# Far keys gathered as fp32 rows by one one-hot matmul and turned by a rank table

**Profiler page.** One profiled execution on the slowest core, in us unless ns is written; L12 is line 12 of the kernel. 1 busy time (PEld: TensorE's weight loads), 2 busy tenths in 40 slices (PEclk: granted clock), 3 DMA queues, 4 the chain that ended last, 5 costly groups with the idle time before them and its releaser, 6 DMA issues. The chain is left out here.

```text
span 1184.1 us, 23070 instructions
## 1 busy us (share of the span) xinstructions
PE 965.1 (81%) x8624; PEld 563.3 (48%) x8624; DVE 802.6 (68%) x1627; ACT 657.0 (55%) x1676; POOL 269.7 (23%) x198
## 2 busy tenths in 40 slices
PE   3788979688688987878769897978976889796895
PEld 2253452467335344356633534436762353534673
DVE  3645879498453697859827289786973539885985
ACT  1365557466436565747544656565663654674674
POOL 0322640000042372000103247000102307500000
PEclk9999989899689999889979998898978999987997
DMA  8010000774001010167301001037620100016650
GB/s 295 1 32 9 19 21 33 126 125 72 9 9 25 9 24 20 53 131 124 47 8 28 6 10 24 20 93 126 110 26 7 32 1 19 16 32 141 116 82 8
DMA packets 236477, 61.91 MB, mean 52 GB/s; under 512 B 221152, under 2 KB 231904, under 8 KB 236000
## 3 DMA queue, kind: packets, MB, share of 16 engines
q1 hardware_dynamic: 236352, 60.28, 25.2%
HBM read 45.45 MB, written 7.47 MB: 45 GB/s over the span
## 5 line engine op out<-in xcount | busy, mean ns | idle before, releaser
L2037 DVE TENSOR_REDUCE xnT<-PS 32x64 f32<-32x192 f32 x256 | 90.8, 355 | 35.8 <-ACT V L1914 32.6
L1663 PE MATMUL PS<-onehot,CX 128*96 128x512 bf16 x320 | 87.5, 407 | 32.4 <-DVE onehot L2012 28.5
L1898 ACT ACTIVATE KC<-PS 96x1024 bf16<-96x1024 f32 x64 | 65.0, 1016 | 59.0 <-PE PS L1663 58.9
L800 ACT ACTIVATE S<-PS,nmax 128x128 f32<-128x128 f32 x256 | 89.9, 396 | 13.1 <-DVE nmax L1036 13.1
L1883 POOL TENSOR_TENSOR SC<-SC,jrec 128x1280 f32<-128x1280 f32 x12 | 28.9, 2409 | 289.9 <-DVE jrec L2069 289.9
L1673 PE MATMUL PS<-onehot,XR 128*96 128x128 bf16 x1280 | 86.9, 225 | 1.1 <-DVE KR L2020 1.0
L1673 PEld LDWEIGHTS PS<-onehot,XR 128*96 128x96 bf16 x1280 | 80.6, 128 | 10.6 <-DVE KR L2020 7.4
L788 ACT ACTIVATE sq<-PS 128x512 f32<-128x512 f32 x64 | 38.1, 595 | 81.1 <-PE PS L448 60.5
L715 POOL TENSOR_TENSOR S<-S,rrec 128x1024 f32<-128x1024 f32 x32 | 60.7, 1896 | 78.3 <-DVE rrec L1041 78.2
L1701 PE MATMUL PS<-q3c,KC 96*128 96x128 bf16 x512 | 62.8, 227 | 14.7 <-DVE xnT L2037 11.7
L447 PE MATMUL PS<-hT,wts 128*128 128x512 f32 x128 | 70.3, 632 | 5.1 <-ACT hT L778 4.0
(11 more groups left out here) (246 smaller groups left out, 2278.2 us busy)
## 6 DMA issues: line engine op xcount, KB each, us to landing
q3c<-q_scratch SPq DMA_DIRECT2D x96, 96.0 KB, 3.3
q3r<-q_scratch SPq DMA_DIRECT2D x96, 96.0 KB, 3.7
idxb<-idx_scratch SPq DMA_DIRECT2D x32, 256.0 KB, 3.7
xn<-idx_scratch SPq DMA_DIRECT2D x32, 256.0 KB, 4.5
v<-v SPq DMA_DIRECT2D x56, 128.0 KB, 2.3
q_scratch<-q3s SPq DMA_DIRECT2D x16, 384.0 KB, 2.8
consts<-consts_dram SPq DMA_DIRECT2D x1, 2691.5 KB, 9.0
wts<-weights_dram SPq DMA_DIRECT2D x1, 2560.0 KB, 20.0
```

The lines of the kernel that those rows point to most:

```text
L800: last = op(S[:, i, h, :], reg[:, h // 4, (h % 4) * P:(h % 4 + 1) * P], ACT.Exp, bias=nmax[:, i, h:h + 1], accum_out=rsum[:, i, h:h + 1])
L1663: last = mm(k.Z[0:96, e, :], k.CX[:, j, :], onehot[:, n % 2, j, e * 512:(e + 1) * 512], start=(j == 0), stop=(j == i))
L1898: op(KC[:, i % 2, :, :].rearrange("p t (g r) -> p t g r", g=GR)[:, :, :, q * RB:(q + 1) * RB], k.Z[0:96, :, :].rearrange("p a (r g t) -> p ...
L2037: last = ve.tensor_reduce(SN[32 * g:32 * g + 32, :, 8 * o:8 * o + 8].rearrange("p h t -> p t h"), part, AX.X, ALU.add)
```

**Old kernel.**

| | us |
|---|---|
| time, median of 3 | 1181.49 (1178.93 to 1184.9) |
| span of the profiled execution | 1184.1 |
| PE busy | 965.1 |
| DVE busy | 802.6 |
| ACT busy | 657.0 |
| POOL busy | 269.7 |
| DVE score reductions, line 2037, 256 in all | 90.8 |
| DVE one-hots, line 2012, the first of their two buffers, 80 in all | 46.2 |
| mean granted TensorE clock | 0.922 |

**Computes.**

```python
c_kv = x @ W_dkv                                  # 32 wide
I = einsum(relu(q_i . k_i), idx_w)                # index scores; the last 64 tokens always count
_, idx = top_k(I, 96)                             # 64 local + 32 far tokens for each query
key_c = (c_kv @ W_uk)[idx];  value = (c_kv @ W_uv)[idx]
query_r = pope(c_q @ W_qr, position angles)       # 8 heads x 32
key_r = pope((x @ W_kr)[idx], angles of the rank in the list, 0..95)   # one head of 32
# pope(x): softplus(x) = (a, b);  (a cos - b sin, a sin + b cos)
scores = (query_c . key_c + query_r . key_r) * scale
s = softmax(scores) @ value @ W_out
```

**Change tried.** The key rows `G` of a token are kept once as fp32: softplus of its rope key, the same with halves swapped, and its latent values (3 x 32 columns). A unit is now 32 tokens with all their 32 ranks. One fp32 one-hot matmul per half and source tile gathers the unit's rows; the gathered 96 x 1024 block is multiplied by a table of the rank's cosine and sine, by VectorE straight from PSUM for even units, by a ScalarE copy and a GpSimd product for odd ones. One fp32 matmul for each token scores its 32 keys against 8 query columns and, by 32 columns of an identity, hands out the values. The rank turns and all bf16 splits leave `bridge`; queries go from SBUF to SBUF by 18 transfers.

```diff
 # project
+                    mm(k.Wb[:, 96 * i:96 * i + 96]..., k.xnT[:, i * P + WIN:i * P + WIN + P], k.gather_w, start=True, stop=True)
+            def gathered_magnitude(): ... ACT.Abs     # then Exp, Ln, and on DVE max + add: softplus of G
-            for g in range(GR):
-                sp.dma_start(k.scratch.rearrange("r (i g t) -> g r i t", g=GR, t=32)[g], k.idx_h[32 * g:32 * g + 32, :, :])
+            for i in range(TILES):
+                sp.dma_start(k.picks[tile(i), :], k.idx_h[:, i, :]).then_inc(a.far_idx_stored, 16)
 # bridge
-            turn(m); take_off(m, 0); take_off(m, 1)          # m = 0..7, and 24 rank_part on ACT and DVE
-            rope_hi, rope_rest, rope_mid, rope_lo, content_hi, content_rest, content_mid, content_lo, group_content
+            def move_rope(c):
+                sp.wait_ge(a.qa_ready, c + 1)
+                for hh in range(GR):
+                    for row in (0, 32):
+                        sp.dma_start(k.QS[row:row + 32, GR * c + hh, :], qa[32 * hh:32 * hh + 32, c, :])
+            def move_content(): ...                          # 2 transfers
 # attend, TensorE
-                    for j in range(i + 1):
-                        last = mm(k.Z[0:96, e, :], k.CX[:, j, :], onehot[:, n % 2, j, e * 512:(e + 1) * 512],
-                for r in range(RB):
-                    for j in range(i + 1):
-                        last = mm(k.Y[0:96, r // 4, (r % 4) * P:(r % 4 + 1) * P], k.XR[:, j, q * RB + r, :],
-                                  onehot[:, n % 2, j, r * P:(r + 1) * P], start=(j == 0), stop=(j == i))
+                    tiles = range(i + 1) if e or not i else range(i)
+                    for j in tiles:
+                        last = mm(reg[0:96, e, :], k.G[:, j, :], onehot[:, n % 2, j, e * 512:(e + 1) * 512],
+                                  start=(j == 0), stop=(j == tiles[-1]))
-                    mm(out, KC[:, i % 2, t, :], q3c[:, :, GR * t:GR * t + GR], start=True, stop=False)
-                    last = mm(out[:, 0:96], KR[:, i % 2, t, :], q3r[:, :, GR * t:GR * t + GR], start=False, stop=True)
+                for u in range(8):
+                    for g in range(GR):
+                        t = 8 * g + u
+                        last = mm(reg[32 * g:32 * g + 32, u, :], keys[:, t, :], QX[:, n % OCT, t, :], start=True, stop=True)
 # attend, GpSimd
+            def place_queries(n): ...                        # a copy of 96 x 256, once a unit
+            def turn_keys(n):                                # odd units
+                nc.gpsimd.tensor_tensor(keys, keys, k.rank_tab.unsqueeze(1).broadcast_to([96, UT, FAR]), ALU.mult)
 # attend, ScalarE: copy_keys(n) of odd units for 25 keep_content and keep_rope
 # attend, VectorE
-    onehot = sb("onehot", [P, 2, TILES, RB * P], BF)
+    onehot = sb("onehot", [P, 2, TILES, UT * FAR])           # fp32
+                    cols = slice(512, 1024) if i and j == i else slice(0, 1024)
+                ve.tensor_tensor(keys, reg[0:96, :, :]..., k.rank_tab..., ALU.mult).then_inc(a.kf_even, 1)   # even units
-                for g in range(GR):
-                    last = ve.tensor_reduce(SN[32 * g:32 * g + 32, :, 8 * o:8 * o + 8]..., part, AX.X, ALU.add)
+                ve.tensor_copy(SN[:, :, 8 * o:8 * o + 8]..., reg[:, :, 0:HEADS]).then_inc(a.far_ready, 1)
```

More of the change, by code:

```diff
@@ L37 @@
 NEG = -1.0e30
-RB = 8
 GR = P // 32
@@ L140, in constants @@
     put("negpi", -np.pi)
[L142 to L153, removed]
+    ang = (WIN + np.arange(FAR))[None, :] * theta[np.arange(32) % HALF][:, None]
+    flip = np.where(np.arange(32) < HALF, -1.0, 1.0)[:, None]
+    rot = np.zeros((3 * 32, r.n), np.float32)
+    rot[0:32, r.at["rank_c"][0]:r.at["rank_c"][1]] = np.cos(ang)
+    rot[0:32, r.at["rank_s"][0]:r.at["rank_s"][1]] = -np.sin(ang)
+    rot[32:64, r.at["rank_c"][0]:r.at["rank_c"][1]] = np.sin(ang) * flip
+    rot[32:64, r.at["rank_s"][0]:r.at["rank_s"][1]] = np.cos(ang) * flip
+    rot[64:96, r.at["rank_c"][0]:r.at["rank_c"][1]] = 1.0
     return a, rot
@@ L235, in __init__ @@
         self.ckvs_ready = sem("ckvs_ready")
[L236 to L239, removed]
+        self.gk_abs = sem("gk_abs")
+        self.gk_exp = sem("gk_exp")
+        self.gk_log = sem("gk_log")
+        self.gk_soft = sem("gk_soft")
         self.pool_prod = sem("pool_prod")
@@ L426, in latent_windows @@
                 for i in range(TILES):
[L427 to L430, removed]
+                    mm(k.Wb[:, 96 * i:96 * i + 96].rearrange("p (a d) -> p a d", d=32),
+                       k.xnT[:, i * P + WIN:i * P + WIN + P], k.gather_w, start=True, stop=True)
+                for i in range(TILES):
+                    last = mm(k.Wb[:, 96 * TILES + 32 * i:96 * TILES + 32 * i + 32], k.xnT[:, i * P:i * P + P],
+                              W("dkv4", 0, CKV), start=True, stop=True)
                 last.then_inc(rW.full, 1)
@@ L659, in _ @@
                         sp.dma_start(v[half(0), 0, i + 1, :], v[half(1), 1, i, :]).then_inc(a.v_shifted, 16)
-            sp.wait_ge(a.far_idx_ready, 1)
-            for g in range(GR):
-                sp.dma_start(k.scratch.rearrange("r (i g t) -> g r i t", g=GR, t=32)[g],
-                             k.idx_h[32 * g:32 * g + 32, :, :]).then_inc(a.far_idx_stored, 16)
-            sp.wait_ge(a.far_idx_stored, 16 * GR)
+            for i in range(TILES):
+                if i < TILES - 1:
+                    sp.wait_ge(a.far_idx_kept, i + 1)
+                else:
+                    sp.wait_ge(a.far_idx_ready, 1)
+                sp.dma_start(k.picks[tile(i), :], k.idx_h[:, i, :]).then_inc(a.far_idx_stored, 16)
+            sp.wait_ge(a.far_idx_stored, 16 * TILES)
         @block.gpsimd
@@ L1214, in bridge @@
     hnb, glb, hidb, x2b = sb("hnb", [P, L]), sb("glb", [P, 2, L]), sb("hidb", [P, 3, L]), sb("x2b", [P, L])
-    qcT, qa = sb("qcT", [P, 2, L]), sb("qa", [P, 2, L])
+    qa = sb("qa", [P, 2, L])
     soft, prod, prodb = sb("soft", [P, 2, 2, L]), sb("prod", [P, 2, L]), sb("prodb", [P, 2, L])
-    q3s = sb("q3s", [P, 2, 2, 3, L], BF)
-    rX, rY, rZ, rW, rU = (Region(full) for full in a.latents_full)
-    rX1 = Region(a.odd_full)
+    _, rY, rZ, rW, rU = (Region(full) for full in a.latents_full)
     last_layer = LAYERS - 1
-    CONTENT, ROPED = 0, 1
     def tile(i):
         return slice(i * P, (i + 1) * P)
[L1226 to L1230, removed]
     def content_bank(c):
         return ((7, rU), (6, rW))[c]
[L1235 to L1244, removed]
     with nc.Block() as block:
@@ L1249, in _ @@
             mm = nc.tensor.matmul
[L1251 to L1264, removed]
             def rope_queries(c):
@@ L1635, in attend, with far_bank, gathered, copied @@
     o_sb = k.soft_kr[:, 1, 0:2 * D].rearrange("p (n d) -> p n d", n=2)
-    rX, rY, rZ, rW, _ = (Region(full) for full in a.attend_full)
+    rX0, rY, rZ, rW, _ = (Region(full) for full in a.attend_full)
+    rX1 = Region(a.odd_full)
     def octet_out(qd):
         return k.Wb[32 * qd:32 * qd + CKV, 0:256]
-    def quad_region(i, o):
-        if i < TILES - 1:
-            return k.X, rX
-        return (k.Y, rY) if o % 2 == 0 else (k.Z, rZ)
+    def far_bank(n):
+        return (k.X[:, n % 2, 0:8 * NQ].rearrange("p (t c) -> p t c", c=NQ), (rX0, rX1)[n % 2])
+    def gathered(n):
+        return ((k.Y, rY), (k.Z, rZ))[n % 2]
+    def copied(n):
+        return (a.kf_even, a.far_copied)[n % 2], n // 2 + 1
+    def keys_of(n):
+        return KF[:, n % OCT, :, :], ((a.kf_even, a.kf_odd)[n % 2], n // 2 + 1)
+    def far_read(waiter, n):
+        if n >= 0:
+            r = far_bank(n)[1]
+            waiter.wait_ge(r.full, r.nth(f"fs{n}"))
     def tile(i):
@@ L1654, in _, with gather @@
             mm = nc.tensor.matmul
-            def gather_content(n):
-                i = n // QTR
+            def gather(n):
+                i = n // OCT
+                reg, r = gathered(n)
                 pe.wait_ge(a.onehot_ready, n + 1)
-                rZ.start(pe, f"gc{n}", a.kc_ready, n + 1)
+                r.start(pe, f"g{n}", *copied(n))
                 for e in range(2):
-                    for j in range(i + 1):
-                        last = mm(k.Z[0:96, e, :], k.CX[:, j, :], onehot[:, n % 2, j, e * 512:(e + 1) * 512],
-                                  start=(j == 0), stop=(j == i))
-                last.then_inc(rZ.full, 1)
@@ L1667, in gather_rope @@
-            def gather_rope(n):
-                i, q = n // QTR, n % QTR
-                rY.start(pe, f"gr{n}", a.kr_far_ready, n + 1)
-                for r in range(RB):
-                    for j in range(i + 1):
-                        last = mm(k.Y[0:96, r // 4, (r % 4) * P:(r % 4 + 1) * P], k.XR[:, j, q * RB + r, :],
-                                  onehot[:, n % 2, j, r * P:(r + 1) * P], start=(j == 0), stop=(j == i))
-                last.then_inc(rY.full, 1)
-            def local_scores(i):
-                rX.start(pe, f"ls{i}", a.lmasked, i + 1)
-                for h in range(HEADS):
```

(298 more changed lines are left out.)

403 lines of the change are left out of this document (125 added, 278 removed).

**Forecast.** The prediction took TensorE and VectorE to share the limit; per batch, attend 13 us longer less 10 saved in project and bridge gave 3 to 4, about 15 in four: 1196 us, range 1155 to 1230.

**After the run.** Slower: a run takes 18.8% more time than it did.

The changed kernel takes 1406.15 us (median of 4 runs, 1405.22 to 1407.6) against 1182.58 for the kernel before in the runs beside it: ratio 1.1881, interval 1.1837 to 1.1925. The prediction was 1196, with a range of 1155 to 1230.

What follows compares the result with a forecast made beforehand.

Steps and rivals of the forecast that it cites:

- that the kernel would give idle time back: In attend: lighter VectorE score taking and vanished query loads offset part of 25 us more TensorE work, leaving 13 us longer.
- the gather at 58 us a batch: In attend: 68 fp32 gather matmuls per batch, 0.86 us each in two passes, 58 us.
- 22 us a batch were reckoned for it: In attend: the new fp32 gather takes 58 us a batch, against about 36 us for the old bf16 matmuls.
- 2 and 8 were forecast: Per batch: perhaps 2 us saved at project's end by one-piece index store, 8 in bridge by dropped turns and splits.
- 1.0 was estimated: In attend: new score matmuls, 32 a unit, take about 1.0 us against 0.8 for old scores, 3 us more.
- The rival named then: In attend: TensorE waited for VectorE's reductions, new work fills the waits; attend +4 us, time 1157 us; chance of faster 0.29.

**Why the prediction was wrong.**

**The main cause.** The changed kernel lost the time to two things of about equal size: waits of TensorE that the order of work on VectorE and ScalarE makes, and the fp32 gather, whose matmuls cost 0.86 us at full clock where bf16 ones cost 0.22. With only the order of a few steps on those two engines changed, so that each does what frees a bank or feeds TensorE before it waits for the next gathered keys, the new kernel took 1265.25 us, 1.072 of before, where it had 1.188: 0.116, or 137 us of 1182.58. With the gather in bf16 as well, 1136.95 us, 0.964 of before: another 0.109, 129 us (that run also rounds keys and values to bf16 and has narrower one-hots). What is left of the change is a gain of 0.036, 43 us. -43 + 129 + 137 = +223, the measured loss. By the intervals of the ratios each share is uncertain by some 10 us. The shares also depend on which is undone first: the bf16 gather alone came to 1.046, so that the order is worth 0.082 with a bf16 gather, and the gather 0.142 in the changed kernel's own order. With only one of them undone the kernel stayed slower than before (1.072 and 1.046); only with both undone was it faster.

**The failed step: that the kernel would give idle time back.** The prediction counted 25 us more of TensorE work a batch in attend, and then let VectorE's lighter score taking and the vanished query loads take 12 of them back from old waits, for 13 us in all. Attend grew by 67: TensorE was busy 33 us longer (87.6 to 121.0), and its idle time did not fall but rose by 34 (25 to 59). There was little to give back. In the kernel before, TensorE's far scores waited for the score reductions (line 2037) and the query loads 14 us in the whole run, under 4 a batch:

```profile
PE PS L1663 <- DVE onehot L2012: 28.5, 18, 6.0
...
PE PS L1701 <- DVE xnT L2037: 11.7, 20, 1.0
...
PE PS L1701 <- DMA q3r<-q_scratch: 2.3, 4, 0.9
```

And the prediction took the hand-written order of the new kernel as free of cost. The trace shows that a queue keeps its order: at 955.21 us VectorE took keys of a gather that had just ended, and only then the maximum over one tile's scores and the mask that empties the next tile's local scores out of PSUM; TensorE, which needs those banks, waited from the gather's end until 959.70. Twelve such waits in the run make 54.3 us. ScalarE's copy of the values stood behind the keys of the next gather in the same way, and the transpose that turns the output back waited 4.5 us for it. With only VectorE's steps moved the kernel took 1332.19 us (ratio 1.1245), with only ScalarE's 1333.89 (1.1252): each queue made about 75 us of loss by itself, and the sum of both, 149, is near the 137 of both at once. The Trainium skill, "TensorE: Matmul & The Clock Gate", section "Architectural detail: the array is 16× 32×32, not 1× 128×128", says that the queues of ScalarE and VectorE are strictly first in, first out; these timelines agree: a mask whose scores were ready at 950.7 us ran at 958.42, behind keys that came at 955.2.

**The clock.** The prediction priced the gather at 58 us a batch, from records 0.43 us apart. At full clock that holds: 14 records took 6.25 us. In attend of the changed kernel the gather was busy 75.6 us a batch; with the better order, which left the gather as it was, 65.5 (first the changed kernel, then the better order):

```profile
L1510 PE MATMUL PS<-onehot,GW 128*96 128x512 f32 x136 | 75.6, 710 | 10.0 <-DVE onehot L1827 10.0
```

```profile
L1510 PE MATMUL PS<-onehot,GW 128*96 128x512 f32 x136 | 65.5, 629 | 7.4 <-DVE onehot L1827 7.3
```

TensorE's clock in that stage was 0.80 of full on average, and 0.90 with the better order (0.87 in the kernel before): behind the waits of 4.5 us the first records came 0.85 us apart, at 1.2 GHz, and 14 took 7.74 us. So a wait can cost more than its length, though not each does: in the run with the better order 14 records took 6.25 us right behind a wait of 2.3. Of the 38 us by which attend got shorter there, 24 were idle time and 14 shorter busy time. Ten spin matmuls ahead of each of six waits of a batch gave back 17 us of the run, though they did none of the work that was waited for.

**The fp32 gather was seen, but priced too low.** 22 us a batch were reckoned for it: 58 less the 36 of the old gather. In the traces the new one was busy 75.6 us a batch in attend, at a clock of 0.80, and the old one 43.7, at 0.87: a difference of 32. The run with the gather in bf16 makes another comparison, with the same 68 matmuls as one record each (26.5 us busy a batch, at a clock of 0.78), and there it was worth 129 us in four batches, 32 each.

**What was right.** Project and bridge got shorter by 6.0 and 6.8 us a batch where 2 and 8 were forecast. The 64 records of the new scores took 0.80 us at full clock, where 1.0 was estimated. VectorE's work did get lighter: it was busy 72.7 us of the 180 of attend, where it had 79.0 of 113. The rival named then, that VectorE's reductions were what TensorE waited for and that the new work would fill those waits, was wrong, too: by the rows above the far scores waited for them 11.7 us in the whole run, 3 a batch.

**What to carry to other kernels.**

When a change makes one step longer, or lets an engine serve a new one, read the written order of every queue that takes its output: each entry that waits for the long step holds all that stands behind it, also what the long step's own engine needs next. Busy sums do not show this; here no engine was busy for more than 121 of 180 us, and the stage had grown by 60%. Put the work that frees a buffer or feeds the critical engine ahead of the wait for the long step, and judge a change of precision or layout only after its order has been set anew. On TensorE look for slow records behind a wait, and count them with it.

**What the runs showed of the hardware.**

VectorE's one-hots, read from SBUF and written to SBUF, were held up beside GpSimd's work. One of 128 x 1024 fp32 took 0.75 us, and 3.63 us while GpSimd filled one block and cleared another. VectorE at the start of attend after:

```profile
883.75 0.75 DVE L1827 TENSOR_SCALAR onehot<-idxb,consts 128x1024 f32<-128x1024 f16 x1 [3.00 <-PEq L2180]
...
889.80 3.63 DVE L1827 TENSOR_SCALAR onehot<-idxb,consts 128x1024 f32<-128x1024 f16 x1
```

GpSimd at the same time:

```profile
888.40 3.59 POOL L1676 COPY QX<-consts 96x4096 f32<-96x4096 f32 x1 [44.36 <-issue]
891.94 0.95 POOL L1678 MEMSET PB<- 128x1024 f32 x1
```

Later in the stage, beside GpSimd's product for an odd unit, three one-hots took 3.51 us (at 925.96), where three others took 1.80 with GpSimd idle (at 959.56); the gather behind the slow ones waited 4.41 us for them.

The Trainium skill, "GPSIMD Engine Reference", section "1. Specifications", states that GpSimd's interfaces to SBUF are shared with VectorE; these rows agree. The change raised GpSimd's work in attend from 9 to 42 us a batch. No run took it away, so its price here is not known. TensorE's waits for one-hots were 28.5 us in the whole run before, 39.5 after and 31.4 with the better order; its waits for GpSimd's own products of probabilities were 6.7, 6.7 and 16.4. Neither rise, of 11 and of 10 us, is near the loss of 220.

An fp32 one-hot of 1024 columns written from fp16 took 0.75 us, not twice the 0.48 of a bf16 one in the kernel before (medians). On TensorE the wider type cost four times as much: 0.86 us for a gather matmul, where the bf16 one cost 0.22.
